# Macaron stack on eight cores: folded output projection, query and key halves placed by DMA, ternary layers without scaled input

## The diff under test

The value projection and W_out are folded at the start: per head W_v W_out is one 128x128 matrix, so a head's values are 128 wide and its weighed values are already its share of the layer's output. Per head they are divided and added into x: even heads, and the last odd one, by VectorE in one operation; the other odd ones by ScalarE and then GpSimd. The turns and the output matmuls go. Halves of queries and keys are made for both heads in one operation on 128 partitions, and four DMAs per pair (before: two) lay them out, in a buffer for 4 pairs. The keys' bias is added by ScalarE and the positions by GpSimd. The first attention multiplies its exponentials by the scaled W_proj directly. The ternary layers turn x itself and apply the deviation at the end, with weights whose row means are taken out. The planner's assumed durations, ranks and stages are other numbers.

```diff
-G = 2
+G = 4
 HG = H // G
 PG = PAIRS // G
-VW = 96
+VW = C + 1
...
+SLOTS = 4
...
+        qk_parts = sb("qk_parts", [P, 2, 4, SLOTS, S], F32R)
         q_twice, k_ones = qk_parts[:, :, 0], qk_parts[:, :, 1]
         k_parts, q_rest = qk_parts[:, :, 2], qk_parts[:, :, 3]
-        k_sum = sb("k_sum", [P, 2, S])
+        halves_of = sb("halves_of", [P, 2, 4, S], F32R)
+        q_hi, k_hi, k_lo, q_lo = (halves_of[:, :, i] for i in range(4))
+        k_sum, k_biased = sb("k_sum", [P, 2, S]), sb("k_biased", [P, 2, S])
...
+        def vo_turn_pe(half):
+            def run(pe):
+                pe.wait_ge(u["attn1_w_loaded"], 16)
+                if half:
+                    pe.wait_ge(u["vo_T"], half)
+                else:
+                    pe.wait_ge(u["bout_ready"], 1)
+                for i in range(HALF_PAIRS):
+                    at = 2 * HD + (half * HALF_PAIRS + i) * P
+                    mm = pe.transpose(banks[VO_BANK][:, i * P:(i + 1) * P], w1_raw[:, at:at + P], ident[:, :])
+                mm.then_inc(u["vo_turned"], 1)
+            return run
+        def vo_turned_act(half):
+            def run(act):
+                act.wait_ge(u["vo_turned"], half + 1)
+                act.copy(wvT[:, half * HALF_PAIRS:(half + 1) * HALF_PAIRS, :],
+                         banks[VO_BANK][:, :].rearrange("p (i c) -> p i c", c=P)).then_inc(u["vo_T"], 1)
+            return run
+        def vo_pe(i):
+            def run(pe):
+                half, par = divmod(i, 2)
+                r = slice(par * D, (par + 1) * D)
+                pe.wait_ge(u["attn1_b_loaded"], 16 * 4)
+                pe.wait_ge(u["vo_T"], 2)
+                if i:
+                    pe.wait_ge(u["vo_lo"], i)
+                for k in range(HALF_PAIRS):
+                    mm = pe.matmul(banks[VO_BANK][:, k * P:(k + 1) * P], wvT[r, half * HALF_PAIRS + k, :],
+                                   wout[r, half * HALF_PAIRS + k, :], start=True, stop=True)
+                mm.then_inc(u["vo_ready"], 1)
+            return run
+        def vo_hi_act(i):
+            def run(act):
+                act.wait_ge(u["vo_ready"], i + 1)
+                act.copy(wvo_hi[:, vo_heads(i), :], banks[VO_BANK][:, :].rearrange("p (h c) -> p h c", c=C)
+                         ).then_inc(u["vo_hi"], 1)
+            return run
+        def vo_lo_dve(i):
+            def run(dve):
+                dve.wait_ge(u["vo_hi"], i + 1)
+                dve.tensor_tensor(wvo_lo[:, vo_heads(i), :], banks[VO_BANK][:, :].rearrange("p (h c) -> p h c", c=C),
+                                  wvo_hi[:, vo_heads(i), :].bitcast(F32), ALU.subtract).then_inc(u["vo_lo"], 1)
+            return run
+        VO_GROUPS = 4
...
+                elif step == "mix":
                     eng.wait_ge(q["v_copied"], s + 1)
+                    if shared(s, at):
+                        eng.wait_ge(q["exp_ready"], J * (s + 1))
                     for j in range(J):
-                        eng.wait_ge(q["exp_ready"], J * (s + 1) if shared(s, at) else J * s + j + 1)
+                        eng.wait_ge(q["share_ready"], J * s + j + 1)
                         for c in range(J):
-                            mm = eng.transpose(halves(A, S)[:, c, j * P:(j + 1) * P],
-                                               prob[:, s, j * S + c * P:j * S + (c + 1) * P], ident[:, :])
-                    mm.then_inc(q["pT_ready"], 1)
+                            mm = eng.matmul(halves(A, S)[:, c, j * P:(j + 1) * P],
+                                            prob[:, s, j * S + c * P:j * S + (c + 1) * P],
+                                            shares[:, s, j * C:(j + 1) * C], start=True, stop=True)
+                    mm.then_inc(q["mix_ready"], 1)
...
+                    for c in range(J):
+                        mm = eng.matmul(bank_b(s, at), v0[:, s, c * P:(c + 1) * P], mixed[:, s, c * S:(c + 1) * S],
+                                        start=(c == 0), stop=(c == J - 1))
...
+        def tern_update(dve, q, s, y):
+            dve.wait_ge(q["y_ready"], s + 1)
+            dve.wait_ge(q["rstd"], s + 1)
+            dve.wait_ge(q["bias_added"], s + 1)
+            for j in range(J):
+                dve.scalar_tensor_tensor(out=x[:, s, j, :], in0=y[:, j, :], scalar=rstd[:, s, j:j + 1],
+                                         in1=x[:, s, j, :], op0=ALU.mult, op1=ALU.add).then_inc(q["updated"], 1)
...
+            PLAN = (("pe", "turn", 0.22, SIDE), ("dve", "stats", 0.57), ("act", "turned", 0.38, SIDE),
+                    ("pool", "bias", 0.74, SIDE), ("dve", "moments", 0.34), ("pe", "project", 0.45, SIDE),
+                    ("pool", "deviation", 1.05), ("dve", "update", 0.7))
...
+        MISC_USES = [(0, 1, "values", 7, 1)] + [(1 + k, 1, "values", k, 0) for k in range(5)] + [
+            (6, 0, "tern turn", 0, 1), (6, 1, "values", 5, 0), (7, 0, "tern project", 0, 1), (7, 1, "values", 6, 0)]
...
-                    eng.wait_ge(again_placed[t.pr], 32 * (t.b + 1))
-                    eng.wait_ge(q["k_lo_ready"], 2 * (t.n + 1))
+                    eng.wait_ge(crossed[t.at], 32 * (t.n // SLOTS + 1))
+                    eng.wait_ge(placed[t.at], 32 * (t.n // SLOTS + 1))
...
-            def output(pairs, j, out):
-                for i in pairs:
-                    mm = eng.matmul(out, o1T[:, i, j * P:(j + 1) * P], wout[:, i, :],
-                                    start=(i == 0), stop=(i == PAIRS - 1))
-                return mm
...
+            def divide_odd(t):
+                eng.wait_ge(q["rden_ready"], 2 * (t.n + 1))
+                k = t.n - t.b
+                wait(eng, q["odd_added"], k - 1)
+                for j in range(J):
+                    eng.activation(o_odd[:, k % 2, j, :], o_head(t, 1)[:, j, 0:C], ACT.Copy,
+                                   scale=rden1[:, t.slot, 1, j:j + 1]).then_inc(q["odd_divided"], 1)
...
+                    eng.copy(k_hi[:, t.slot], k_sum[:, t.slot, :]).then_inc(q["k_hi_ready"], 1)
...
-                        eng.copy(k_ones[r, par, t.pr, :], k_sum[r, t.slot, :]).then_inc(q["k_hi_ready"], 1)
...
+                    eng.activation(k_biased[:, t.slot, :], banks[K_BANK][:, 0:S], ACT.Identity,
+                                   bias=bqk[:, 1, t.pr:t.pr + 1]).then_inc(q["k_biased"], 1)
...
-                        eng.activation(q_twice[r, par, t.pr, :], banks[Q_BANK][r, 0:S], ACT.Identity,
-                                       bias=bqk[r, 0, t.pr:t.pr + 1]).then_inc(q["q_hi_ready"], 1)
+                    wait_halves_placed(eng, t.back(2))
+                    eng.activation(q_hi[:, t.slot], banks[Q_BANK][:, 0:S], ACT.Identity,
+                                   bias=bqk[:, 0, t.pr:t.pr + 1]).then_inc(q["q_hi_ready"], 1)
...
+            def divide(t, par):
+                start = added(t.n - 1) + J * par
+                if par and on_dve(t, par):
+                    eng.wait_ge(q["odd_added"], (PAIRS - 1) * (t.b + 1))
+                    eng.wait_ge(q["x_added"], start)
+                    eng.tensor_tensor(x[:, t.b], x[:, t.b], odd_sum[:, t.b % 2], ALU.add).then_inc(q["x_added"], 1)
+                    start += 1
+                eng.wait_ge(q["pv_ready"], 2 * t.n + par + 1)
+                if par:
+                    wait(eng, q["odd_divided"], J * (t.n - t.b - 1))
+                eng.reciprocal(rden1[:, t.slot, par, :], o_head(t, par)[:, :, C]).then_inc(q["rden_ready"], 1)
+                if not on_dve(t, par):
+                    return
+                eng.wait_ge(q["rden_ready"], 2 * t.n + par + 1)
+                wait(eng, q["x_added"], start)
+                for j in range(J):
+                    eng.scalar_tensor_tensor(out=x[:, t.b, j, :], in0=o_head(t, par)[:, j, 0:C],
+                                             scalar=rden1[:, t.slot, par, j:j + 1], in1=x[:, t.b, j, :],
+                                             op0=ALU.mult, op1=ALU.add).then_inc(q["x_added"], 1)
...
+                    eng.scalar_tensor_tensor(out=q_lo[:, t.slot], in0=banks[Q_BANK][:, 0:S],
+                                             scalar=bqk[:, 0, t.pr:t.pr + 1], in1=q_hi[:, t.slot].bitcast(F32),
+                                             op0=ALU.add, op1=ALU.subtract).then_inc(q["q_lo_ready"], 1)
...
+            eng.tensor_tensor(k_lo[:, t.slot], k_sum[:, t.slot, :], k_hi[:, t.slot].bitcast(F32),
+                              ALU.subtract).then_inc(q["k_lo_ready"], 1)
...
+                    eng.tensor_tensor(k_sum[:, t.slot, :], k_biased[:, t.slot, :], pos[:, :],
+                                      ALU.add).then_inc(q["k_sum_ready"], 1)
...
+                    eng.tensor_tensor(odd_sum[:, t.b % 2], o_odd[:, k % 2],
+                                      odd_sum[:, t.b % 2] if t.pr else bout_b[:, :].unsqueeze(1).to_broadcast([P, J, C]),
+                                      ALU.add).then_inc(q["odd_added"], 1)
...
+                        eng.dma_start(qk_parts[o, par, 0:3:2, t.at, :].bitcast(F32),
```

(142 more changed lines are left out.)

556 lines of the change are left out of this document (247 added, 309 removed).

## The computation

```python
x = x + 0.5 * ffn(layernorm(x))                 # receptance-gated FFN, token shift
x = x + attn0(layernorm(x))                     # one 128-wide head, softmax(q k^T / sqrt(8)) v, W_proj
x = x + 0.5 * ffn(layernorm(x))
x = x + 0.5 * tern(layernorm(x))                # weight: -1, 0 or 1 times alpha; plus bias
x = x + attn1(layernorm(x))
x = x + 0.5 * tern(layernorm(x))

def attn1(x):                                   # 16 heads of 64
    q, k, v = split(x @ W_qkv + b_qkv)
    k = k + pos_enc                             # sin/cos table, the same for all heads
    attn = softmax(q @ k.T / 8)
    return (attn @ v).reshape(s, 1024) @ W_out + b_out
```

## Where the time went without the edit

| What | Value |
|---|---|
| Time, median of 3 runs (lowest to highest) | 245.05 us (244.35 to 245.2) |
| Profiled execution: its own time, and its span | 244.05 us, 241.4 us |
| PE, DVE, ACT, POOL busy | 228.9, 160.4, 151.2, 89.4 us |
| PE's share of the chain that ended last | 87% |
| Busy from 60 to 85 us: PE, DVE, ACT, POOL | 23.88, 22.49, 18.72, 14.16 us of 25 |
| Busy from 85 to 110 us: PE, DVE, ACT, POOL | 24.99, 18.02, 17.98, 8.93 us of 25 |
| Idle-filling transposes (L1034) on the chain, 8 to 62 us | 10.2% of it |
| DMA: moved, mean rate | 12.91 MB, 53 GB/s |

### One profiled run, no edit

How to read it: one execution, slowest core, us unless ns; L and a number is a source line. 1 busy time by engine, 2 the same in 40 slices (tenths; PEclk the granted TensorE clock), 3 DMA queues, 4 the chain that set the end, 5 groups by cost and what they waited for, 6 DMA issues and landing times.

```text
span 241.4 us, 6841 instructions; the slowest of 8 cores (239.9 to 241.4 us)
## 1 busy us (share of the span) xinstructions
PE 228.9 (95%) x1798; PEld 216.0 (89%) x1798; DVE 160.4 (66%) x429; ACT 151.2 (63%) x354; POOL 89.4 (37%) x143
## 2 busy tenths in 40 slices
PE   6899999898899999999999999999999999999983
PEld 6688798778789999999999999999999999999972
DVE  4667478679998875869757766665876666654131
ACT  5355782589885778686657787763887786334200
POOL 3474247646765322345323323322333322220002
PEclk9799999999999999999999999999999999999999
DMA  4871000013221312111320222221032321100000
GB/s 123 185 231 46 1 3 1 1 46 87 58 57 40 74 44 51 44 47 44 72 63 18 65 53 68 70 68 44 5 87 48 90 67 44 47 2 0 25 0 22
DMA packets 13771, 12.91 MB, mean 53 GB/s; under 512 B 1646, under 2 KB 13608, under 8 KB 13608
## 3 DMA queue, kind: packets, MB, share of 16 engines
q1 hardware_dynamic: 13588, 12.42, 20.9%
q10 hardware_dynamic: 148, 0.07, 0.1%
HBM read 3.49 MB, written 0.52 MB: 17 GB/s over the span
## 4 chain that ended last, share of the span: by engine, by line
PE 87%; issue 4%; ACT 3%; POOL 2%; DVE 2%; POOLq 0%; DVEq 0%; ACTq 0%
PE bank L1116 24%; PE bank L1100 7%; PE bank L1101 6%; PE bank L1079 6%; PE bank L1122 6%; PE bank L1172 3%; PE bank L1061 3%; PE bank L1062 3%; PE bank L1063 3%; PE bank L1034 2%; PE bank L409 2%; PE bank L457 2%; PE bank L451 2%; PE bank L458 2%; PE bank L463 2%
## 5 line engine op out<-in xcount | busy, mean ns | idle before, releaser
L1351 POOL TENSOR_TENSOR qk_parts<-k_sum,qk_parts 64x256 fp32r<-64x256 f32 x64 | 46.7, 730 | 72.8 <-ACT qk_parts L1256 67.6
L1116 PE MATMUL bank<-v,p 128*128 128x96 f32 x512 | 64.7, 274 | 0.1
L1116 PEld LDWEIGHTS bank<-v,p 128*128 128x128 f32 x512 | 61.5, 191 | 1.7 <-issue 0.9
L1283 DVE TENSOR_REDUCE nm<-bank 128x2 f32<-128x512 f32 x64 | 44.0, 688 | 24.5 <-PE bank L1079 24.0
L1218 ACT ACTIVATE p<-bank 128x512 f32<-128x512 f32 x64 | 35.8, 595 | 19.3 <-PE bank L1101 18.4
L1100 PE MATMUL bank<-qk_parts 128*128 128x256 f32 x128 | 34.4, 298 | 0.1
L1264 ACT ACTIVATE qk_parts<-bank,bqkv 64x256 fp32r<-64x256 f32 x64 | 30.0, 469 | 5.1 <-PE bank L1063 2.9
L1101 PE MATMUL bank<-qk_parts 128*128 128x256 f32 x128 | 32.3, 281 | 0.0
L1322 DVE SCALAR_TENSOR_TENSOR qk_parts<-bank,bqkv,qk_parts 64x256 fp32r<-64x256 f32 x64 | 30.6, 479 | 1.7 <-ACT qk_parts L1264 0.6
L1079 PE MATMUL bank<-qk_parts 128*128 128x256 f32 x128 | 28.9, 307 | 0.1
L1256 ACT CAST qk_parts<-k_sum 64x256 fp32r<-64x256 f32 x64 | 25.9, 404 | 2.6 <-DVE k_sum L1335 1.1
(11 more groups left out here) (137 smaller groups left out, 416.7 us busy)
## 6 DMA issues: line engine op xcount, KB each, us to landing
qk_parts<-qk_parts SPq DMA_DIRECT2D x64, 128.0 KB, 2.5
outputs<-in_L_attn_W_qkv SPq DMA_DIRECT2D x1, 1536.0 KB, 12.7
qk_parts<-m_rows SPq DMA_DIRECT2D x64, 1.0 KB
wout<-in_L_attn_W_out SPq DMA_DIRECT2D x1, 512.0 KB
out<-x SPq DMA_DIRECT2D x4, 128.0 KB, 1.9
x<-in_x SPq DMA_DIRECT2D x1, 384.0 KB, 5.3
w_raw<-in_L_attn_w_qkv SPq DMA_DIRECT2D x1, 192.0 KB, 4.4
x<-in_x SPq DMA_DIRECT2D x1, 128.0 KB, 2.1
```

The costliest lines, as they stand in the source:

```text
L1116: mm = eng.matmul(o_pair()[:, par, j, :], p1[:, t.slot, par, c, j * P:(j + 1) * P], v1[:, c, 2 * t.pr + par, :], start=(c == 0), stop=(c = ...
L1283: eng.tensor_reduce(nm1[:, t.slot, par * J:(par + 1) * J], halves(MAX_BANK, S), AX_X, ALU.max, negate=True).then_inc(q["max_ready"], 1)
L1351: eng.tensor_tensor(k_parts[r, par, t.pr, :], k_sum[r, t.slot, :], k_ones[r, par, t.pr, :].bitcast(F32), ALU.subtract).then_inc(q["k_lo_re ...
```

## On the chip

The edit cost 6.8% of the run time.

| | Before | Changed |
|---|---|---|
| Median | 245.12 us (244.35 to 245.64) | 262.21 us (260.77 the fastest) |
| Ratio, changed to before | | 1.068 (95% interval 1.0621 to 1.0739) |
| Profiled execution: its own time, and its span | 244.05 us, 241.4 us | 260.77 us, 259.2 us |
| DMA moved | 12.91 MB | 29.70 MB |

What follows compares the result with a forecast made beforehand. It took TensorE to bound the kernel from about 60 us on: 245.05 - 14.7 - 7.0 + 11.0 + 1.5 + 3.0 - 2.0 - 2.5 = 234.35 us. It predicted 234.4 us, likeliest between 229 and 243 us.

Steps and rivals of the forecast that it cites:

- what leaves or joins TensorE's work there counts in full: From about 60 us on, TensorE, busy 25.00 of 25 us, bounds the kernel, so its added or removed work changes the time fully.
- the strongest way to the other side: In the pairs, placing 768 KB instead of 256 KB makes TensorE wait 0.4 us in each of 32: 12.8 us, ending about 248.
- Its arithmetic on the load: In the pairs, moving 768 KB instead of 256 KB each would raise the DMA share from 21% to near 63%.
- TensorE's terms: TensorE's work in the pairs: output matmuls and turns leave, wider values and weighing columns join.
- Outputs and turns out: In the pairs, TensorE loses the output matmuls, 14.7 us, and 64 turns, 7.0 us.
- wider values in: Values twice as wide give TensorE 16 more parts of three passes at 0.23 us, adding 11.0 us.
- 129 columns instead of 96: TensorE's weighing in the pairs grows by 0 to 0.06 us for each of 64, say 1.5 us.
- The shorter ternary and first-attention chains give back perhaps 2 us: Before the pairs saturate TensorE, shorter chains at the start were to save perhaps 2 us.
- The folding of the value projection and W_out: 8 transposes and 16 matmuls on TensorE, 4.4 us; partly replacing idle-filling transposes, so say 3 us net added.
- The end: From 229.65 to 239.22 us, the copy, normalisation and last projection drop out of the other 6.6 us, saving about 2.5 us.

## Afterwards

### Why the prediction missed

**The direction missed; the step that failed is "what leaves or joins TensorE's work there counts in full".** It held TensorE to be the limit after the change because it was the limit before, at 25.00 us busy of 25. In the changed kernel TensorE is busy 20.0 to 24.4 us of 25 through the pairs: it waits for DMAs and their issuing instead.

**The main cause is the volume of the DMAs that place the halves of queries and keys.** They raise the copies per pair of heads from 256 to 768 KB. With the two placing DMAs cut from 256 to 128 KB each, and the number of DMAs and all waits kept, the kernel took 243.9 us instead of 261.8, against 245.1 before the change. (The number of packets fell with the bytes; which of the two counts was not separated.) The volume acts by at least two routes. Landings of the 256 KB copies take 4.0 us in the median, up to 5.9 on the chain, and the halves had two slots to wait in; with four slots the kernel took 256.5 us. And SyncE, which issues all six DMAs of a pair, is held 1.88 us in the median by the two of 1 KB that follow the large ones, against 1.30 us with the smaller copies; in the late pairs its issues and short pauses fill 5.05 of 5.14 us a pair. With one of the 1 KB DMAs issued by ScalarE the kernel took 254.0 us, though the late pairs still took 5.05 us each, so SyncE was not their only limit. Both edits together brought 9.4 us in the median of the eight cores, where the cut in volume brought 17.7; by what route the other 8.3 us come stays open.

**This very route was named as the strongest way to the other side, as a wait of TensorE of 0.4 us in each of 32 pairs while landings grow, and priced at 12.8 us, with a chance of 0.09.** Added to its sum of 234.35 us that makes 247.15, where it wrote about 248. Its arithmetic on the load was right (a DMA share of 0.63 forecast, 0.49 to 0.67 measured). What it lacked was the serial part: it counted the load of the DMA engines and their landings, not SyncE's own time. The timeline of the kernel before showed two issues of 1 KB taking 1.29 us; six such issues are 3.9 us of the 5.2 us between pairs. The 1.3 us left were used up by what that timeline could not show: pauses of 0.61 us a pair between issues, and 0.6 us that the large copies added to the two small ones.

**The sizes of TensorE's terms were about right.** Outputs and turns out, wider values in, 129 columns instead of 96: the sum forecast was 9.2 us less in 32 pairs, 0.29 us a pair. With the volume cut TensorE is full again (24.99 to 25.00 us of 25 from 137 to 212 us), and pairs 12 to 28 took 76.4 us against 82.6 before, 0.39 us a pair. Eight records of the weighing took 0.89 us against 0.86, 1.9 us for 64 of them where 1.5 was assumed.

**"The shorter ternary and first-attention chains give back perhaps 2 us" had the wrong sign.** The first maxima of a pair were placed at 71.4 us instead of 61.0. Sample 0 is behind already in the first attention, whose maxima are reduced at 23.9 us instead of 20.9, and the cut in volume brings the first placing back by 0.9 us on the slowest core, 2.5 us in the median of the eight. The folding of the value projection and W_out was priced at 3 us, from 8 transposes and 16 matmuls at 4.4 us (at its own prices they make 4.6); with TensorE's part of it left out the kernel took 256.8 us, 4 to 5 us less, though the first placing moved by 1.1 us only. The 57 idle-filling transposes of the start (10.1 us busy) are gone as well, and the start is still later. What delays it otherwise (the newly planned order and the rewritten first layers remain) was not tried, and stays open. It is also why the kernel with less volume only equals the one before. By the median of the eight cores, its start takes 7.5 us more and pairs 0 to 12 take 2.6 us more, while pairs 12 to 28 gain 5.8 us and the rest gains 5.4 us.

**The end came shorter, but less than forecast.** From the last weighing to the last update it took 9.6 us before and 5.7 us after, where the forecast comes to 4.1 us. The 25 transposes that keep TensorE busy, off the chain before, now lie on it for 2.73 us.

**A cost that the prediction did not name: the granted clock.** In the changed kernel core 0 waited for a placing at about 80 us, and its clock then fell; core 3 waited too, kept its clock, and ended 3.6 us earlier. The other cores fall in line: the four whose clock between 80 and 90 us was 0.74 to 0.83 (cores 0, 4, 6 and 7) ended at 258.2 to 259.2 us, the four at 1.00 at 255.4 to 255.9 us. So some 3 us of this execution's loss go with the clock. Core 0 and then core 3 in the same stretch, with clock, DMA share and GB/s last:

```profile
80.00:90.00 10.00, 7.38 (x40) 6.67 (x39) 4.33 (x11) 4.53 (x13) 2.78 (x4) 0.74 0.51 123
```

```profile
80.00:90.00 10.00, 7.05 (x51) 6.07 (x50) 4.43 (x12) 5.43 (x16) 3.54 (x6) 1.00 0.52 126
```

The chain of core 0 with the wait, and eight records of the weighing behind it twice in 1.71 to 2.06 us, where core 3 took 1.13 and 0.89:

```profile
79.22 4.62 DMA qk_parts<-halves_of
85.36 2.06 PE bank L1195 x8
...
89.98 1.71 PE bank L1195 x8
```

That is the lower level, 1.2 GHz. The slowest core sets the time, so a core whose clock fell counts. The Trainium skill, TensorE: Matmul & The Clock Gate, in "Loop structure matters more than you think", has TensorE slowed by waits for a DMA inside a loop; the rows of core 0 agree, and core 3, with 4.28 us on its chain for a like landing, shows that a wait of similar length need not do it.

### What to carry to other kernels

A full engine bounds the time only as long as nothing else gets fuller: when a change takes work from it and gives DMAs in return, add up the time of the queue that issues them per round, with the measured 0.6 to 0.7 us for each and the pauses between them (0.6 us for six here), and compare it with the round, not the bandwidth alone. Where little is left, large copies can use it up. Keep small DMAs that others wait for away from the queue that carries large ones, and give copies as many slots as their landing needs. To find whether it is the number or the volume, halve the volume and keep the number. When cores end apart, compare the median core too: here the slowest one hid 2 us of what an edit brought.

### What the runs showed of the hardware

- An issue held SyncE for 0.67 us (the crossing copies of 128 KB) and 0.61 us (the placing ones of 256 KB) in the median, so the larger copy does not take longer to issue. What is longer behind large copies is the issue of the next ones: the two of 1 KB took 0.63 and 0.62 us in the median behind copies of 128 KB, and 0.77 and 1.04 us behind copies of 256 KB. Why the queue holds back was not tried.
- Copies of 128 KB within the chip's SBUF landed in 2.4 to 2.5 us in the median at DMA shares from 0.21 (before) to 0.67 (changed), those of 256 KB in 4.0 us. The Trainium skill, DMA: Bandwidth & Descriptors, "Anatomy of one DMA — SWDGE (gpsimd) path", fits 2.0 us plus the bytes over 436,000 per us, for the path by GpSimd; that gives an estimate of 2.3 and 2.6 us. The first is near the trace, the second is not; here SyncE issued the copies, and several were in flight at once.
- With both reliefs together, cores that run the same program ended 7.6 us apart in one execution (244.7 and 252.3 us, with granted clocks of 0.995 and 0.971), while the kernel before kept its eight within 1.5 us (239.9 to 241.4 us).
